# Attention and ternary feed-forward layer: first products made twice, y clipped by max(0, x), the norm from sums, the last batch's butterflies on two engines

### What is the reference?

```python
x = x + xattn(layernorm(x), ctx, Wq, bq, Wk, bk, Wv, bv, Wo, bo)   # x, ctx: (32, 128, 512)
x = x + ffn(layernorm(x), w_gate, w_up, w_down)

def layernorm(x):                      # over the last axis
    return (x - mean(x)) / sqrt(var(x) + 1e-5)
def xattn(x, c, ...):                  # 8 heads of 16 channels, 512 positions
    q, k, v = Wq @ x + bq, Wk @ c + bk, Wv @ c + bv
    q, k = rope(q), rope(k)            # half of each head's channels
    return Wo @ (softmax(q.T @ k / 4) @ v) + bo
def act_quant(x):                      # per row, 8 bits
    s = 128 / max(max(abs(x)), 1e-5)
    return clip(round(x * s), -128, 127) / s
def weight_quant(w):                   # -1, 0, 1 by the mean of abs(w)
    s = 1 / max(mean(abs(w)), 1e-5)
    return clip(round(w * s), -1, 1) / s
def ffn(x, ...):                       # inner size 2048
    g, u = (act_quant(x) @ weight_quant(w).T for w in (w_gate, w_up))
    return act_quant(fwht(silu(g) * u)) @ weight_quant(w_down).T   # fwht: Walsh-Hadamard
```

### What does the change do?

- `score_max` makes the product of batch 0 twice into the same bank; VectorE waits for the second.
- VectorE, not GpSimd, sets the ones of the first two stacks, whole tiles and not one row; the loads of a stack wait for it.
- `norm1_stats` and `norm1_apply` move from VectorE to ScalarE: the mean from a sum, the variance from a sum of squares.
- `whole_y` and `clip_y` become one ScalarE pass, max(0, top - y) with top = ROUND + 127; `yT_out` turns it back as 127 - y.
- For the last batch, VectorE makes the second half's gate products and butterflies (`tail_half`), GpSimd the first half's.
- The orders of the calls on all engines, of the banks (`RING`) and of the transfers are new. The load of the second half of the gate weights comes later, behind the first batch's statistics.

```diff
-RING = {"up3": 3, "down": 4, "yT1": 4, "wo": 2, "v": 0, ...
+RING = {"yT0": 4, "yT1": 4, "down": 4, "wo": 2, "v": 0, ...
...
+                    if b < 2:
+                        sp.wait_ge(set_rows, b + 1)
...
-                pe.matmul(s1[p][:, :], q_stack[k][0:STACK, h, 128 * c:128 * (c + 1)],
-                          k_stack[k][0:STACK, h, :], start=True, stop=True).then_inc(s1_full[p], 1)
+                for _ in range(2 if b == 0 else 1):
+
+                    last = pe.matmul(s1[p][:, :], q_stack[k][0:STACK, h, 128 * c:128 * (c + 1)],
+                                     k_stack[k][0:STACK, h, :], start=True, stop=True)
+                last.then_inc(s1_full[p], 1)
...
-                pe.wait_ge(had16_done, 2 * b + 1 + j // 2)
+                if b == B - 1 and j > 1:
+                    pe.wait_ge(tail_done, 1)
+                else:
+                    pe.wait_ge(had16_done, 2 * b + 1 + j // 2)
...
-                act.activation(yq[:, 1024 * j:1024 * (j + 1)], ys[:, 1024 * j:1024 * (j + 1)], ACT.Copy, bias=-ROUND) \
-                   .then_inc(whole, 1)
+                act.activation(yq[:, 1024 * j:1024 * (j + 1)], ys[:, 1024 * j:1024 * (j + 1)], ACT.Relu, scale=-1.0,
+                               bias=top[:, :]).then_inc(yq_done, 1)
...
-                                              bank(f"yT{j}")[:, :].bitcast(BF16), ACT.Copy))
+                                              bank(f"yT{j}")[:, :].bitcast(BF16), ACT.Copy, scale=-1.0, bias=127.0))
+
+            def norm1_stats(b):
...
+                link(act.activation(xn[:, :], x_in[:, k, :], ACT.Identity, accum_out=st1[:, 0:1]))
+
+                link(act.activation(st1[:, 1:2], st1[:, 0:1], ACT.Copy, scale=-1.0 / T))
+                link(act.activation(xn[:, :], x_in[:, k, :], ACT.Square, bias=st1[:, 1:2], accum_out=st1[:, 2:3]))
+                act.activation(ve1[:, :], st1[:, 2:3], ACT.Copy, scale=1.0 / T, bias=LN_EPS).then_inc(var1_done, 1)
+
+            def norm1_apply(b):
...
+                act.activation(st1[:, 3:4], st1[:, 1:2], ACT.Copy, scale=rs1[:, 0:1]).then_inc(shift_done, 1)
+                act.wait_ge(shift_done, b + 1)
+                act.activation(xn[:, :], x_in[:, b % 2, :], ACT.Identity, scale=rs1[:, 0:1], bias=st1[:, 3:4]) \
+                   .then_inc(xn_done, 1)
...
+            for k in range(2):
+                dve.memset(k_stack[k][:, :, :], 1.0).then_inc(set_rows, 1)
...
-                norm1_chain.link(dve, dve.bn_stats(st1[:, :], x_in[:, k, :]), before_special=True)
-                norm1_chain.link(dve, dve.bn_aggr(mv1[:, :], st1[:, :]))
...
+            def tail_half(b):
+
+                if b != B - 1:
+                    return
+                for j in (2, 3):
+                    moved(dve, f"gate{j}", b)
+                    moved(dve, f"up{j}", b)
+                    zj = z[:, 512 * j:512 * (j + 1)]
+                    dve.tensor_tensor(zj, zj, th[:, j % 2, :], ALU.mult).then_inc(tail_steps, 1)
+                dve.wait_ge(tail_steps, 2)
+                dve.wait_ge(had16_done, 2 * b)
+                for stage in range(3):
+                    butterfly(dve, stage, 1).then_inc(tail_steps, 1)
+                    dve.wait_ge(tail_steps, 3 + stage)
+                dve.wait_ge(had8_steps, 6 * b + 3)
+                butterfly(dve, 3, 1).then_inc(tail_done, 1)
...
-                dve.tensor_scalar(half, half, 127.0, None, ALU.min).then_inc(yq_done, 1)
...
-            for k in range(2):
-                pool.memset(k_stack[k][STACK:STACK + 1, :, :], 1.0).then_inc(ones_rows_set, 1)
-                pool.wait_ge(ones_rows_set, k + 1)
```

More of the change, by code:

```diff
@@ L278, in unstaged, with butterfly @@
                 engine.wait_ge(ternary, UPTO[2])
+        def butterfly(engine, stage, half):
+            src, dst = ((z, z_tmp), (z_tmp, z))[stage % 2]
+            d = 128 << stage
+            lo, hi = (1024 * half, 1024 * (half + 1)) if stage < 3 else (0, INTER)
+            a = src[:, lo:hi].rearrange("p (g two n) -> p g two n", two=2, n=d)
+            o = dst[:, lo:hi].rearrange("p (g two n) -> p g two n", two=2, n=d)
+            if stage == 3:
+                return engine.tensor_tensor(o[:, :, half, :], a[:, :, 0, :], a[:, :, 1, :],
+                                          ALU.subtract if half else ALU.add)
+            engine.tensor_tensor(o[:, :, 0, :], a[:, :, 0, :], a[:, :, 1, :], ALU.add)
+            return engine.tensor_tensor(o[:, :, 1, :], a[:, :, 0, :], a[:, :, 1, :], ALU.subtract)
         @block.sync
@@ L585, in step @@
                 scores(t - 2, 25)
+                score_max(t - 1, 21)
+                score_max(t - 1, 22)
+                weigh(t - 2, 5)
                 score_max(t - 1, 23)
-                weigh(t - 2, 5)
                 scores(t - 2, 26)
@@ L618, in step @@
                 hadamard(t - 3, 3)
+                score_max(t, 3)
                 gate_rows(t - 2)
-                score_max(t, 3)
                 xq_transpose(t - 2)
                 scores(t - 1, 0)
+                score_max(t, 4)
                 scores(t - 1, 1)
-                score_max(t, 4)
                 gate_up(t - 2, "gate", 0)
+                gate_up(t - 2, "up", 0)
                 scores(t - 1, 2)
-                gate_up(t - 2, "up", 0)
                 scores(t - 1, 3)
+                gate_up(t - 2, "gate", 1)
@@ L629, in step @@
                 scores(t - 1, 4)
-                gate_up(t - 2, "gate", 1)
+                gate_up(t - 2, "up", 1)
                 scores(t - 1, 5)
                 weigh(t - 1, 0)
-                gate_up(t - 2, "up", 1)
+                scores(t - 1, 6)
+                scores(t - 1, 7)
                 score_max(t, 5)
-                scores(t - 1, 6)
-                gate_up(t - 2, "gate", 2)
-                score_max(t, 6)
-                project(t + 1, "q")
-                scores(t - 1, 7)
@@ L640, in step @@
[L640 to L643, removed]
+                project(t + 1, "q")
+                score_max(t, 6)
+                scores(t - 1, 8)
+                score_max(t, 7)
+                project(t + 1, "k")
+                gate_up(t - 2, "gate", 2)
                 scores(t - 1, 9)
                 scores(t - 1, 10)
+                score_max(t, 8)
                 score_max(t, 9)
                 weigh(t - 1, 1)
+                scores(t - 1, 11)
@@ L648, in step @@
                 score_max(t, 10)
-                bias_product(t)
-                scores(t - 1, 11)
+                scores(t - 1, 12)
                 score_max(t, 11)
-                scores(t - 1, 12)
                 gate_up(t - 2, "up", 2)
                 scores(t - 1, 13)
+                scores(t - 1, 14)
+                gate_up(t - 2, "gate", 3)
+                scores(t - 1, 15)
                 score_max(t, 12)
-                gate_up(t - 2, "gate", 3)
-                scores(t - 1, 14)
+                scores(t - 1, 16)
@@ L850, in step @@
[L850 to L874, removed]
+                norm1_apply(t + 1)
+                exps(t - 1, 2)
+                sign_piece(t - 2, 2, 4)
@@ L875, in step @@
+                exps(t - 1, 3)
+                tanh(t - 2, 0)
+                exps(t - 1, 4)
+                tanh(t - 2, 1)
+                exps(t - 1, 5)
+                load_weights(t, 1, 1)
+                abs_piece(t + 1, 0, 0)
                 round_y(t - 3, 0)
                 sign_piece(t - 2, 2, 5)
+                abs_piece(t - 1, 2, 1)
+                load_weights(t + 3, 0, 0)
                 exps(t - 1, 6)
-                whole_y(t - 3, 0)
-                sign_piece(t - 2, 2, 6)
+                exps(t - 1, 7)
@@ L890, in step @@
-                abs_piece(t - 1, 2, 3)
+                abs_piece(t + 1, 0, 1)
                 exps(t - 1, 12)
                 exps(t - 1, 13)
+                sign_piece(t, 0, 1)
+                exps(t - 1, 14)
                 sign_piece(t, 0, 2)
-                exps(t - 1, 14)
-                yT_out(t - 3, 0)
+                abs_piece(t - 1, 2, 3)
+                exps(t - 1, 15)
+                tanh(t - 2, 2)
+                abs_piece(t, 1, 0)
                 abs_piece(t - 1, 2, 4)
@@ L909, in step @@
                 exps(t - 1, 22)
+                abs_piece(t + 1, 0, 2)
                 exps(t - 1, 23)
+                yT_out(t - 3, 0)
+                abs_piece(t - 1, 2, 5)
+                exps(t - 1, 24)
                 second_part(t + 1)
-                abs_piece(t + 1, 0, 2)
-                abs_piece(t, 1, 1)
+                abs_piece(t + 1, 0, 3)
+                exps(t - 1, 25)
+                sign_piece(t + 1, 0, 0)
+                sign_piece(t - 2, 2, 7)
+                abs_piece(t - 1, 2, 6)
+                sign_piece(t, 0, 3)
+                exps(t - 1, 26)
+                exps(t - 1, 27)
+                exps(t - 1, 28)
+                exps(t - 1, 29)
+                exps(t - 1, 30)
+                abs_piece(t, 1, 2)
+                load_weights(t, 2, 0)
```

(100 more changed lines are left out.)

207 lines of the change are left out of this document (59 added, 148 removed).

### What does the profiler show before the change?

The page is one execution under the profiler, slowest core; times in us unless marked ns, Lnnn a source line. Parts: engine busy times, 40 slices in busy tenths (PEclk is TensorE's granted clock), DMA queues, the critical chain, the costliest instruction groups (busy, mean ns, idle before and its releaser), DMA issues.

```text
span 1529.7 us, 30990 instructions
## 1 busy us (share of the span) xinstructions
PE 1424.7 (93%) x11042; PEld 743.8 (49%) x11042; DVE 1322.4 (86%) x2331; ACT 1082.5 (71%) x1777; POOL 1098.7 (72%) x812
## 2 busy tenths in 40 slices
PE   1688999999999999999999999999999999999983
PEld 1215455545555555455555544555555444555442
DVE  2768899999999999999999999999999999998641
ACT  3586677778777777787777777877777777777762
POOL 4124777887777778877777788777777887777674
PEclk9688999999999999999999999999999999999996
DMA  8861434434234344343244443332434443323000
GB/s 211 223 124 37 66 63 77 70 63 69 61 60 77 63 77 76 58 70 63 58 76 63 77 77 61 66 65 61 70 64 77 77 68 59 69 46 47 15 8 14
DMA packets 81112, 108.12 MB, mean 71 GB/s; under 512 B 9664, under 2 KB 59200, under 8 KB 79936
## 3 DMA queue, kind: packets, MB, share of 16 engines
q1 hardware_dynamic: 77744, 93.56, 35.4%
q10 hardware_dynamic: 3216, 12.58, 2.3%
HBM read 38.73 MB, written 8.39 MB: 31 GB/s over the span
## 4 chain that ended last, share of the span: by engine, by line
PE 71%; ACT 12%; DVE 5%; issue 4%; POOL 4%; DMA 2%; SPq 0%; POOLq 0%; ACTq 0%; DVEq 0%
PE s L469 12%; PE ring L525 12%; PE pv L484 12%; PE s L439 11%; PE ring L560 7%; PE ring L536 6%; ACT region L712 4%; PE ring L413 3%; PE ring L493 2%; ACT parts L779 2%; PE ring L547 2%; PE ring L427 2%; ACT y_last L753 1%; ACT y_last L771 1%; DVE maxima L1009 1%
## 5 line engine op out<-in xcount | busy, mean ns | idle before, releaser
L1009 DVE TENSOR_REDUCE maxima<-s 128x1 bf16<-128x512 f32 x1024 | 668.3, 682 | 60.1 <-PE s L439 55.6
L712 ACT ACTIVATE region<-s 128x512 f32<-128x512 f32 x1024 | 576.0, 597 | 133.3 <-PE s L469 123.8
L439 PE MATMUL s<-region 96*128 96x512 bf16 x1024 | 374.3, 391 | 21.7 <-DVE maxima L1009 11.5
L1274 POOL TENSOR_TENSOR region<-region,th 128x512 f32<-128x512 f32 x128 | 161.8, 1273 | 297.1 <-DVE th L1104 295.3
L469 PE MATMUL s<-region 97*128 97x512 bf16 x1024 | 362.2, 384 | 10.0 <-ACT region L712 4.8
L1265 POOL TENSOR_TENSOR region<-region 128x512 f32<-128x512 f32 x192 | 260.3, 1356 | 12.8
L484 PE MATMUL pv<-region,v_ext 128*17 128x512 f32 x2048 | 264.1, 599 | 0.0
L1266 POOL TENSOR_TENSOR region<-region 128x512 f32<-128x512 f32 x192 | 243.9, 1270 | 0.0
L439 PEld LDWEIGHTS s<-region 96*128 96x128 bf16 x1024 | 99.8, 98 | 198.6 <-DVE maxima L1009 74.2
L469 PEld LDWEIGHTS s<-region 97*128 97x128 bf16 x1024 | 93.2, 98 | 187.7 <-ACT region L712 154.1
L1263 POOL TENSOR_TENSOR region<-region 128x1024 f32<-128x1024 f32 x64 | 149.4, 2355 | 0.1
(11 more groups left out here) (104 smaller groups left out, 1812.0 us busy)
## 6 DMA issues: line engine op xcount, KB each, us to landing
region<-parts SPq DMA_DIRECT2D x384, 128.0 KB, 4.8
x_in<-in_x SPq DMA_DIRECT2D x32, 256.0 KB, 2.6
c_in<-in_ctx SPq DMA_DIRECT2D x32, 256.0 KB, 2.9
rope_c<-region SPq DMA_DIRECT2D x64, 128.0 KB, 2.4
x_res<-in_x SPq DMA_DIRECT2D x32, 256.0 KB, 2.6
out<-o_sb SPq DMA_DIRECT2D x32, 256.0 KB, 2.4
region<-in_wg_t ACTq DMA_DIRECT2D x1, 2048.0 KB, 9.2
region<-in_wu_t ACTq DMA_DIRECT2D x1, 2048.0 KB, 7.3
```

Of the source, the lines that this page charges most:

```text
L439: pe.matmul(s1[p][:, :], q_stack[k][0:STACK, h, 128 * c:128 * (c + 1)], k_stack[k][0:STACK, h, :], start=True, stop=True).then_inc(s1_full ...
L712: act.activation(probs[:, n % 8, :], s2[n % 2][:, :], ACT.Exp, scale=SCALE).then_inc(exp_done, 1)
L1009: dve.reduce_max(maxima[:, c, h:h + 1], s1[p][:, :], AXX).then_inc(s1_max[p], 1)
L1274: pool.tensor_tensor(zj, zj, th[:, j % 2, :], ALU.mult).then_inc(glu_done, 1)
```

### What were the times without the change?

| | |
|---|---|
| time, median of 3 runs | 1534.24 us (1532.8 to 1534.24) |
| profiled execution | 1531.52 us, span 1529.7 us |
| busy share, whole span | PE 93%, DVE 86%, ACT 71%, POOL 72% |
| 300 to 700 us, busy of 400 us | PE 395.52, DVE 373.64, ACT 295.94, POOL 308.29; granted clock 1.00 |
| 0 to 60 us, busy | PE 22.09, DVE 26.80, ACT 22.52, POOL 21.28 |
| 60 to 80 us | PE busy 10.47 of 20 us; granted clock 0.50 |
| 1481 to 1493 us, busy of 12 us | PE 8.40, DVE 5.54, ACT 7.80, POOL 10.84 |
| 1493 to 1505 us, busy of 12 us | PE 0.69, DVE 0.75, ACT 0.00, POOL 11.69 |

### What did the forecast say?

The prediction took the steady part to be bound by TensorE, called busy for 99% of a batch of some 44 us. Its terms, -4 steady, -12 end, -2 start and 0 for doubled products, gave -18, so 1516 us, range 1497 to 1530.

### Did it help?

New time over old: 0.9877, so faster.

The changed kernel takes 1514.67 us (1511.52 to 1515.91), the kernel before on the same chip 1533.52 us: a ratio of 0.9877, 95% interval 0.9861 to 0.9893. The profiled spans are 1529.7 and 1509.7 us, 20.0 us apart, and the medians 18.9: the profiled execution of the changed kernel, 1511.52 us, is the fastest of its four.

What follows compares the result with a forecast made beforehand.

Steps and rivals of the forecast that it cites:

- -4 us in the steady part: Steady batches: -4 us over the run, with the new order as its uncertainty, about 10 us either way.
- -12 at the end: Last batch: VectorE makes the second half beside GpSimd, about -11.5 us; the clip leaving the chain makes it -12.
- -2 at the start: Start: fills of 3.52 us each leave the chain, but ScalarE's norm has more links and loads arrive at about 7 us.
- The first step that failed: Steady part: with TensorE's products per batch unchanged, it can only change through gaps that matmul durations hide.
- VectorE's freed 3.9 us a batch: Steady batch: VectorE loses two clips of 1.17 us, a 0.68 us statistics pass and small ones, some 3.9 us.
- half of 2.38 us: End: one of the two last butterflies stays on the chain, leaving 12.73 - 1.2, about -11.5 us.
- VectorE was taken to be free from the start: End: VectorE was called nearly idle during GpSimd's second-half work, from 1492.28 to 1505.01 us.
- The clip that leaves the chain: End: its removal from the last batch's chain takes the gain from about -11.5 to -12 us.
- GpSimd's fills: Start: fills of 3.52 us each leave the chain ahead of the first norm, part of the -2 us.
- The doubled products: First batch's maxima: if the clock rises, they hide behind the maxima and later products gain; counted as 0.
- the forecast's slow case: First batch, clock staying low: two products take about 1.05 us against 0.71 for 32 of them, +11 us.
- The way in which it could have ended slower: Low clock +11 us, ScalarE's passes delaying exponentials 0.4 us a batch +13, end -12: 1546 us; chance of slower 0.09.

### Why was the prediction right in its sum and wrong in its terms?

**The time was right, 1516 us forecast and 1514.67 measured, but by terms that made up for each other.** Forecast were -4 us in the steady part, -12 at the end and -2 at the start; the traces, cut at ScalarE's copies of the negated maxima of the fourth and of the last batch, show -17.8, -5.4 and +3.2. That the sum came out is luck.

**The main cause: a batch takes 42.92 us in place of 43.55, and the new order of the calls earns most of it.** The first step that failed read the steady part as bound by TensorE at 99% busy: only gaps that its busy time hides could go, VectorE's freed 3.9 us a batch would hardly count, and the order was put into the uncertainty, 10 us either way around -4. The steady part won 17.8 us. This was shown in its place.

- Taken in steps, the clip merged into ScalarE's pass in the old order made a batch 43.44 us (1530.29 us in all), the new order beside that 43.02 (1518.58 us), the norm on ScalarE beside that 42.92. Over 28 batches that is 3.1, 11.8 and 2.9 us: two thirds are the order. Which of its moves earns it was not tried. A piece is visible: TensorE's wait for the transposed input of the gate products went from 3.5 to 0.8 us in 800, some 0.15 us of the 0.42 a batch.
- The steps do not simply add up. The norm on ScalarE cost 0.36 us a batch in the old order (43.80 and 43.44), and the new order with only the clip put back on VectorE took 44.39 us a batch, 1561.14 us in all.
- That loss hangs on where the clip falls, not on its work. Put at two other places of the new order, the clips took 0.59 and 0.42 us in most batches and such a batch 43.0, half a microsecond less than before with the clip still on VectorE; in two batches a clip took 5.28 us, and these took 50.1 and 49.6.
- The clip's cost is not its mean of 1.17 us. With GpSimd idle it took 0.43 us. In the kernel before, one clip of a batch went ahead of GpSimd's butterfly and took 0.41 us, while the butterfly took 1.80 and not 1.27; the other waited for GpSimd and took 1.95. Put back into the new order one of a batch's two took 1.7 us nearly every time, and TensorE, without a free bank, waited 24.0 us in 800 for the maxima, against 0.2 in the changed kernel. The 5.28 us lay across several of GpSimd's operations. The reductions for the maxima, which read the matmul banks, kept their 0.68 us all the while.

The Trainium skill says this of the clip in SBUF — State Buffer, "Who interferes with whom": VectorE and GpSimd share one pair of ports to the on-chip memory, an operation with a scalar can take that pair beside VectorE's own, and when one of these meets one of GpSimd the second to issue is fully blocked for the whole of the first. The trace agrees that one of the two waits (the clip 0.41 us and the butterfly 1.80, or the clip 1.95), and the same section's "never contends" for a reduction agrees with the unchanged 0.68 us. The 5.28 us go further than its sentence, and so do the 1.95: those clips did not get through at the end of the first of GpSimd's operations but only at their next gap.

**The end was sized too high, -12 against -5.4 us.** The mechanism was right: with GpSimd making both halves again the end took 94.9 us from the last batch's negated maxima, as before, and 89.3 with the halves shared. The medians of these two, 1518.32 and 1514.67 us, are 3.7 us apart. Four parts of the size were wrong. One last butterfly was taken to be half of 2.38 us; a single one takes that long, so all of it stays. VectorE was taken to be free from the start; its half waits for the last gates, and its first product begins 5.8 us after GpSimd's first (1472.96 and 1467.16), so GpSimd, whose last butterfly joins both halves, stood 3.38 us for it. The clip that leaves the chain, priced at 0.5 us, gave nothing that shows: with both halves on GpSimd the end took 94.9 us without it and 94.7, in the kernel before, with it. And the two engines slow each other: VectorE's operations took 1.6 to 1.75 us beside GpSimd and 0.69 alone, GpSimd's 1.6 to 1.7 and not 1.27, the last butterfly 3.29 and not 2.36. With nearly all of it on VectorE, and only what VectorE has no time for on GpSimd, the end took 86.8 us and the kernel 1511.58, 3.1 us less but within the intervals.

**The start was forecast 2 us shorter and is 3.2 us longer.** That GpSimd's fills were on the chain of waits was read as their price. The timeline of before shows that they held the norm up by 0.4 us at most: the statistics were done at 8.05 us and the fills at 8.34.

```profile
1.27 7.07 POOL L1233 MEMSET region<- 1x4096 bf16 x2
...
7.90 0.15 DVE L973 TENSOR_SCALAR ve<-mv 128x1 f32<-128x1 f32 x1
8.43 0.56 POOL L1247 TENSOR_TENSOR rs<-ve,half_neg 128x1 f32<-128x1 f32 x1
9.03 0.55 DVE L980 TENSOR_SCALAR xn<-x_in,mv,rs 128x512 f32<-128x512 f32 x1 [0.98 <-POOL rs L1247]
```

In the changed kernel ScalarE's links take more than that, and the first norm ends at 10.96 and not at 9.58 us:

```profile
8.85 0.20 ACT L810 ACTIVATE ve<-st 128x1 f32<-128x1 f32 x1
9.23 0.56 POOL L1285 TENSOR_TENSOR rs<-ve,half_neg 128x1 f32<-128x1 f32 x1 [8.08 <-ACT ve L810]
10.15 0.81 ACT L819 ACTIVATE xn<-x_in,st,rs 128x512 f32<-128x512 f32 x1
```

The transfers for the rotation (rope) behind it landed in 4.40 us in place of 5.61, so the first product for the maxima begins at 40.05 us as it did at 39.97. What is lost comes later.

**The doubled products were forecast to cost nothing, and they are no gain.** In the changed kernel the clock was still at 1.2 GHz (granted 0.50 from 60 to 80 us), and they did not hide: two maxima there followed every 1.82 us and not every 1.39, so 0.91 us each where the forecast's slow case had 1.05; the first negated maxima come at 78.69 in place of 75.65 us. With the products made once the kernel was 2.4 us faster (1512.29 us), and 1.4 and 2.0 us faster in two other versions, each time within the intervals. They do not explain the longer start: of the 3.0 us by which the first negated maxima come later, the three pairs give back 0.8, 1.7 and 0.3, and those of the fourth batch came at 221.34, 220.56 and 220.62 us with single products, and between 218.74 and 221.27 in four executions with double ones. So the +3.2 itself is good to a few us only, and which part of the change lengthens the start stays open.

**The way in which it could have ended slower did not come.** ScalarE's added passes were given 0.4 us a batch of delay. In the new order the norm's move from VectorE made a batch 0.10 us shorter; only in the old order, together with the clip's going, a batch was 0.36 us longer than with the clip's going alone (43.80 and 43.44).

### What carries over to other kernels?

Before taking an operation off VectorE, look at the spread of its durations and not at the mean: one that reads and writes the on-chip memory with GpSimd at work can take four or twelve times its own length, and if its queue also frees the banks that TensorE waits for, that is what it costs. A new order of calls and the work it was made for have to be tried together as well as apart, and a loss apart says little until the places of the moved calls are varied. Here the new work in the old order lost 25 us, 21 of them at the start, where I had put the first norm behind a pass over the weights; the old work in the new order lost 33, and there the clip's place alone cost more than that, 44.39 against 43.0 us a batch; the whole change won 19. And when two engines are given halves of one job, measure an operation of each while the other runs: here both together made two additions in about 1.6 us, and VectorE alone in 1.3.

### What did the hardware show that I had not expected?

- A clip of 1024 bf16 elements a partition on VectorE took 0.43 us with GpSimd idle and 0.41 where it went ahead of a butterfly of GpSimd, which then took 1.80 us and not 1.27. Where it waited for GpSimd it took 1.95 us, and 5.28 when three more of GpSimd's operations followed without a gap.
- VectorE's 128x512 additions of two operands in the on-chip memory went from 0.69 to 1.64 and 1.75 us beside GpSimd's, and GpSimd's from 1.27 to between 1.59 and 1.72: one on each in about 1.6 us, where VectorE alone makes two in 1.3.
- A fill of one partition took GpSimd 3.5 us for 4096 bf16 elements, and VectorE 3.47 us for the same length on all 128 partitions.
